# Joining the two halves of a running maximum before the transposes, and spreading the maxima's three parts with two products

## The diff under test

The two halves (b) of the running maximum are joined by one `tensor_tensor` with max on VectorE, after the last pair of a node tile and ahead of the transposes; TensorE turns one half only (H transposes a node tile instead of 2H, into one bank), and the reduction on VectorE reads H*128 columns instead of 2*H*128. The area of a pair in PSUM grows from 8 to 16 columns and the spread maxima take three banks from bank 5 on instead of two from bank 6 on. For 4 heads an edge tile gets two products instead of three: one of 8 columns that writes parts 0 and 1 side by side, one of 4 columns that adds part 2 to the second of them. VectorE sums the two columns with a reduction and subtracts the sum from `alpha` in an instruction of its own. Layer 2 keeps its one product of three parts an edge tile.

```diff
-BANK_Q, BANK_M = 2, 6
+BANK_Q, BANK_M = 2, 5
-SQ, SM = 32, 8
+SQ, SM = 32, 16
...
-                    parts = 1 if H > 1 else 3
+                    parts = 3 if H == 1 else 2 if bank == BANK_M else 1
...
-                    V.tensor_reduce(m, psf[:, 4 * 512:4 * 512 + 2 * H * P].rearrange("p (b h e) -> p h b e", b=2, h=H), AX.XY, ALU.max).then_inc(z_read[l], 1)
+                    V.tensor_reduce(m, ps[:, 4, 0:H * P].rearrange("p (h e) -> p h e", h=H), AX.X, ALU.max).then_inc(z_read[l], 1)
...
                     dve.wait_ge(m_chain[l], 2 * bnd[j + 1] + (2 * j + 3))
-                    dve.sem_inc(z_in[l], 1)
+                    V.tensor_tensor(run[:, 0, :, :], run[:, 0, :, :], run[:, 1, :, :], ALU.max).then_inc(z_in[l], 1)
...
-                    last = V.tensor_tensor(me[:, t0 * H:(t0 + n) * H].rearrange("p (i x) -> p i x", x=2 * H), al[:, t0 * H:(t0 + n) * H].rearrange("p (i x) -> p i x", x=2 * H), v, ALU.subtract)
+                    last = V.tensor_reduce(me[:, t0 * H:(t0 + n) * H].rearrange("p (t h) -> p t h", h=H), psf[:, (BANK_M * 512 + t0 * SM // 2):(BANK_M * 512 + (t0 + n) * SM // 2)].rearrange("p (t c h) -> p t h c", c=2, h=H), AX.X, ALU.add)
                 link(last)
                 dve.sem_inc(spread_read, 1)
-                if H == 1:
-                    link(V.tensor_tensor(me[:, 0:T], al[:, 0:T], me[:, 0:T], ALU.subtract))
+                link(V.tensor_tensor(me[:, 0:T * H], al[:, 0:T * H], me[:, 0:T * H], ALU.subtract))
...
                         if apart:
                             mm(o.rearrange("p (c q) -> p c q", c=3), onehot, parts[:, j, :, 0:width], start=True, stop=True)
+                            continue
+                        if 4 * width <= stride:
+
+                            o = psf[:, ds(i * stride + (bank * 512 + k // 2 * stride + k % 2 * 2 * width), 2 * width)]
+                            mm(o.rearrange("p (c q) -> p c q", c=2), onehot, parts[:, j, 0:2, 0:width], start=True, stop=False)
+                            mm(psf[:, ds(i * stride + (bank * 512 + k // 2 * stride + k % 2 * 2 * width + width), width)], onehot, parts[:, j, 2, 0:width], start=False, stop=True)
                             continue
...
-                                for b in range(2):
-                                    for h in range(H):
-                                        c = 4 * 512 + (b * H + h) * P
-                                        last = nc.tensor.transpose(psf[:, c:c + P], zw[:, n % 2, b, h, :], ident[:, :])
+                                for h in range(H):
+                                    last = nc.tensor.transpose(ps[:, 4, h * P:(h + 1) * P], zw[:, n % 2, 0, h, :], ident[:, :])
                                 last.then_inc(z_done[l], 1)
```

## The program it belongs to

```python
xr = jnp.einsum('nd,rdf->rnf', x, W)          # one projection per relation, R = 3
oi = xr[etype, dst]
oj = xr[etype, src]
alpha = jax.nn.leaky_relu(oi @ q + oj @ k, 0.2)   # per edge and head
m = jax.ops.segment_max(alpha, dst, num_segments=n_nodes)
e = jnp.exp(alpha - m[dst])
z = jax.ops.segment_sum(e, dst, num_segments=n_nodes)
a = e / (z[dst] + EPS)
out = jax.ops.segment_sum(a[:, :, None] * oj, dst, num_segments=n_nodes) + b
```

## The kernel as it stood

| | |
|---|---|
| time, median of 3 runs | 1691.57 us (1690.39 to 1694.22) |
| the profiled execution's own time | 1689.17 us |
| its span | 1686.9 us |
| TensorE busy | 1523.8 us, 90% of the span |
| VectorE busy | 946.3 us, 56% |
| POOL busy | 1039.5 us, 62% |
| ScalarE busy | 306.2 us, 18% |
| transposes of the maxima (L1221) | x100, 16.1 us busy |
| products that spread the maxima, layer 1 (L1111, 128x4) | x612, 27.7 us busy |
| products that spread the maxima, layer 2 (L1108, 128x3) | x204, 14.9 us busy |

### One profiled run, no edit

One profiled execution on the slowest core, in us unless ns is written; L12 is line 12 of the kernel. 1 busy time (PEld: TensorE's weight loads), 2 busy tenths in 40 slices (PEclk: granted clock), 3 DMA queues, 4 the chain that ended last, 5 costly groups with the idle time before them and its releaser, 6 DMA issues.

```text
span 1686.9 us, 26929 instructions
## 1 busy us (share of the span) xinstructions
PE 1523.8 (90%) x6494; PEld 892.8 (53%) x6494; DVE 946.3 (56%) x2321; ACT 306.2 (18%) x781; POOL 1039.5 (62%) x1170
## 2 busy tenths in 40 slices
PE   6888949999988999799979999967999999799997
PEld 2444525555546555466545555534555566455553
DVE  8555764454540788898868887730644444222332
ACT  2899401111110011001100013240011011000000
POOL 1688146665535587888437776615677773577674
PEclk9988979999995899888979999985899999899998
DMA  9100268887751123111148987751123122699898
GB/s 346 70 20 19 103 227 288 283 265 242 229 157 4 30 58 104 40 30 30 48 140 295 297 297 250 234 184 3 39 49 112 41 49 48 214 300 304 281 304 267
DMA packets 86507, 265.90 MB, mean 158 GB/s; under 512 B 32620, under 2 KB 32995, under 8 KB 86439
## 3 DMA queue, kind: packets, MB, share of 16 engines
q0 software_dynamic: 51840, 199.49, 38.8%
q1 hardware_dynamic: 34598, 65.57, 10.8%
HBM read 233.43 MB, written 31.57 MB: 157 GB/s over the span
## 4 chain that ended last, share of the span: by engine, by line
PE 63%; POOL 11%; ACT 8%; DVE 7%; issue 6%; DMA 3%; DVEq 1%; SPq 0%; POOLq 0%; PEldq 0%; ACTq 0%
PE ps L1203 14%; PE ps L1243 13%; PE ps L1174 13%; POOL ring L464 9%; PE ps L1245 6%; PE ps L1246 6%; PE ps L1108 3%; PE ps L1111 2%; PE ps L1128 2%; DVE stage L719 2%; ACT ring L516 2%; ACT stT L516 2%; ACT stT L515 2%; ACT ring L515 2%; PE ps L990 1%
## 5 line engine op out<-in xcount | busy, mean ns | idle before, releaser
L1203 PE MATMUL ps<-wreg,hT 128*128 128x384 f32 x1440 | 484.7, 499 | 7.4 <-PEq L1196 6.6
L464 POOL DMA_INDIRECT ring<-keys,idxr x360 | 381.3, 1059 | 173.5 <-issue 104.9
L435 POOL DMA_INDIRECT ring<-rows,idxr x304 | 299.9, 987 | 181.9 <-PEq L1231 66.4
L1203 PEld LDWEIGHTS ps<-wreg,hT 128*128 128x128 f32 x1440 | 279.7, 196 | 201.2 <-issue 21.4
L1174 PE MATMUL ps<-ring,zw 128*128 x664 | 232.5, 497 | 20.6 <-DVE zw L804 20.6
L1243 PE MATMUL ps<-ring,zw 128*128 x664 | 221.9, 493 | 12.8 <-DVE zw L967 12.7
L435 POOL DMA_INDIRECT ring<-rows,idx x152 | 148.0, 974 | 131.3 <-PE ps L1174 83.4
L901 DVE TENSOR_TENSOR hn<-hn,al 128x1024 f32 (+1 forms) x166 | 137.5, 828 | 125.3 <-POOL al L477 87.1
L1243 PEld LDWEIGHTS ps<-ring,zw 128*128 128x128 f32 x664 | 125.1, 191 | 106.2 <-issue 36.6
L965 DVE TENSOR_TENSOR ring<-ring,al x166 | 159.2, 959 | 39.2 <-SPq L358 21.9
L1174 PEld LDWEIGHTS ps<-ring,zw 128*128 128x128 f32 x664 | 114.2, 191 | 93.5 <-issue 49.6
(11 more groups left out here) (181 smaller groups left out, 1453.4 us busy)
## 6 DMA issues: line engine op xcount, KB each, us to landing
wreg<-in_L_gnn_W SPq DMA_DIRECT2D x11, 2304.0 KB, 10.5
rows<-stage SPq DMA_DIRECT2D x30, 386.0 KB, 2.6
rows<-stage SPq DMA_DIRECT2D x30, 384.5 KB, 3.1
ring<-keys,idxr POOLq DMA_INDIRECT x360, 2.6
ring<-rows,idxr POOLq DMA_INDIRECT x304, 4.6
rows<-stT SPq DMA_DIRECT2D x10, 384.0 KB, 2.9
xs<-in_x SPq DMA_DIRECT2D x3, 1152.0 KB, 13.4
out_x<-xs SPq DMA_DIRECT2D x9, 384.0 KB
```

What stands on the lines that cost most here:

```text
L435: nc.gpsimd.indirect_dma_start(ring[:, t % (2 * RING), 0:WIDTH[l]], None, rows[l], bass.IndirectOffsetOnAxis(idx[:, t:t + 1], 0)).then_inc ...
L464: nc.gpsimd.indirect_dma_start(kb[:, n % KSEMS, t % KB, 0:4], None, keys[l], bass.IndirectOffsetOnAxis(idxr[:, t:t + 1], 0)).then_inc(k_in ...
L1203: last = mm(ps[:, 2 * (nt % 2) + h, 0:HALF], hT[:, k, nt * P:(nt + 1) * P], wreg[:, r % 2, k, h * HALF:(h + 1) * HALF], start=(k == 0), st ...
```

## On the chip

The edit cost 0.54% of the run time.

The changed kernel takes 1700.6 us (median of 10 runs, 1695.76 to 1704.61) against 1691.08 us for the kernel before beside it: a ratio of 1.0054, 95% interval 1.0042 to 1.0065, so 9.5 us slower. The profiled execution took 1701.53 us, its span is 1699.7 us against 1686.9 us.

The account below looks back on a forecast made before the run. Layer 1's projection stage was taken as led by POOL's key gathers, not TensorE; layer 2 as bound by TensorE. Terms -0.5 + 0.7 + 1.8 - 1.3 + 0.4 = +1.1 us, plus 0.3 semaphores: +1.4, so 1693 us, range 1688.5 to 1699.5.

Parts of the forecast that it names:

- the spread's pace: Spread of layer 1: something per edge tile costs, about 0.16 us, not the number of products; dropping one of three saves nothing.
- a second address costs 0.07 us: Spread of layer 1: one more register operation per edge tile, so an iteration grows by 0.9 us where it isn't prefetched.
- strongest way to slower: Spread: each second address costs 0.16 us, iterations grow 1.9 us, TensorE uses up 3 us slack, rest enters tail: 1699 us.
- earlier iterations are paid for by the transposes saved: Layer 1: saved transposes pay for iterations ahead of the tail; only the tail's two iterations count, +1.8 us.
- The join, predicted near 0: VectorE: joining 512 columns costs about half of 1.22 us, which the halved reduction gives back: near 0.
- The longer sum at the end: VectorE, end of layer 1's stage: three reductions over 1,440 columns take about 1.7 us against 0.97 us, +0.7 us.
- Layer 2, predicted -1.3 us: Layer 2, bound by TensorE: ten transposes fewer at 0.13 us or more give -1.3 us.
- The 0.4 us: Layer 2: a third bank to open and two more reductions give back about 0.4 us.
- the 0.3 us for semaphores: Semaphore time at the last joins, about 0.3 us, added to the sum of +1.1 us.

## Afterwards

### Why the prediction missed

The main cause: in the loop that spreads the maxima each distinct output address made from the loop's register costs TensorE about 0.13 us, and the number of products costs next to nothing. The change removed one product of three for an edge tile (128 edges) and gave one of the two left an address of its own. The period of an iteration of 12 edge tiles went from 2.36 to 3.95 us, the projection stage of layer 1 from 304.8 to 315.0 us, and the kernel from 1691.08 to 1700.6 us. With the two products set to one address and nothing else undone, it was 2.37 us and the kernel took 1694.14 us beside 1694.64 us of the kernel before; with three products at two addresses it was 3.95 us and the kernel 0.53% slower, as with the change (0.54%).

That it is the register operation which costs, and not the writing to a second place, is inferred: each edge tile has two such operations in the trace instead of one, and where TensorE had its instructions queued ahead, edge tiles with two addresses followed each other in 0.05 us. No run wrote to two addresses that need no register. The clock isn't the cause of the longer iterations: with the join alone they took 2.37 us at a granted clock of 0.50 of full speed (717 to 724 us), and in the kernel before 2.37 us at 0.86 (717.4 to 719.8 us).

Point by point:

- The prediction said that the spread's pace is set by something per edge tile and not by the number of products. This was right for all iterations but the first of a node tile (128 nodes and their edges): products at one address follow each other in 0.04 us. In a first iteration that TensorE had queued ahead, the products did count: 36 of them, three to an address, took 1.2 us and 24, two to an address, 0.8 us.
- It said that a second address costs 0.07 us, the length of one register operation in the trace, so 0.9 us an iteration. This step failed, and it is the term that was sized wrong. The iteration grew by 1.58 us, which is 0.13 us an address: the operation's own length in the trace, 46 to 79 ns, is only part of what the queue loses by it. The kernel before already showed a nearer price: 0.15 to 0.16 us for an edge tile with one operation, whatever it held of products. The prediction had that price, but kept it for its strongest way to slower.
- It said that earlier iterations are paid for by the transposes saved, and that only two iterations of the tail count, +1.8 us. This failed with it. The tail, from the last transposes on, grew by 3.7 us, and 6.5 us were lost ahead of it. The spreads grew by 17.9 us in all, and the projections between them took 3.0 us more, against 4.4 us of transposes saved and 5.7 us of waits. So TensorE stopped waiting on VectorE at the end and became the engine that sets the end of the stage, +10.2 us; in the middle VectorE waited 5.3 us for a transpose where it had not waited before. Slack of 3 us at one wait was a small reserve against an addition in every node tile ahead of it.
- The 3.0 us on the projections are a lower clock. In the 18 us after the spread of the first node tile the granted clock was 0.84 of full speed, where before it was 0.91; a block of 48 projection products took 18.3 to 18.5 us four times after the change, against 15.7 to 18.6 us before. This term was not in the sum. That the second address brings it is not shown: with the join alone and the short iterations the same projections took 105.3 us and the clock behind the first spread was 0.83, with both products at one address 102.4 us and 0.92, with three products at two addresses 103.9 us.
- The join, predicted near 0 on VectorE: 0.69 us, and 0.68 us of the reduction left of 1.22 us, so 0.15 us more a node tile. With join and halved transposes alone the kernel took 1690.15 us, ratio 0.9975 (0.9958 to 0.9993).
- The longer sum at the end, predicted +0.7 us: 1.78 us instead of 0.97 us. From the end of the spread to the first aggregation product it was 1.0 us more, subtraction included.
- Layer 2, predicted -1.3 us with 0.4 us given back: its stage measured 256.4 us instead of 256.3 us; with the join alone 255.2 us. The ten transposes fewer did save 1.1 us (2.2 to 1.1 us by their starts), the spreads took 0.5 us less, and the third bank cost 0.2 us. But the projections took 237.8 us instead of 236.3, 0.8 us of it in the first 240 products, which are the same in both kernels and run ahead of any transpose of that layer, at a granted clock of 0.97 instead of 0.98. One profile each doesn't say whether that comes back in other executions. The 0.4 us, and the 0.3 us for semaphores in the sum, were worked out from no row.

The named way to slower, a full 0.16 us an address with TensorE using up its slack and carrying the rest into the tail, at 1699 us, is what happened in kind, at 0.13 us an address; 1700.6 us lies 1.1 us above the range. At this smaller price the stage alone lost 10.2 us, where that way gave 7.4 us for the whole kernel; so it, too, carried too little of the node tiles ahead into the end.

The granted clock in the stretch of the first spread, columns as in the windows view (us, busy time of PE, PEld, DVE, ACT, POOL, granted clock, DMA share, GB/s), kernel before and kernel after:

```profile
714.00:726.00 12.00, 9.70 (x182) 9.05 (x182) 10.74 (x18) 0.16 (x1) 9.76 (x12) 0.71 0.14 34
```

```profile
712.00:732.00 20.00, 17.67 (x124) 12.79 (x124) 17.94 (x30) 0.00 (x0) 16.43 (x16) 0.55 0.11 21
732.00:750.00 18.00, 17.93 (x49) 10.37 (x49) 16.20 (x26) 1.75 (x3) 14.34 (x16) 0.84 0.12 24
```

A mean of 0.55 means that the array ran nearly all of the 20 us of the longer spread at the lower of its two levels, 1.2 GHz, and 0.84 that it stayed there for a part of the projections after it. TensorE had been busy with short products in a slow stream just before. The shorter spread of the kernel with the join alone had 0.52, and 0.83 behind it, so the rows don't tie the clock to the length of the spread. The Trainium skill, page "TensorE: Matmul & The Clock Gate", section "What's actually happening", says that the lower level is the default and that activity releases it; the rise from 0.55 in the spread to 0.84 in the dense projections behind it agrees, while the spread itself stayed at 0.55 although TensorE shows as busy for 17.67 of its 20.00 us.

### What to carry to other kernels

In a loop with register addresses count the distinct addresses, not the products: operands that can share one address, if need be with a part of zeros, cost next to nothing more, and each further address costs 0.13 us here wherever the queue isn't filled ahead. Where it is, the products count: an edge tile took 0.08 us with three and 0.05 us with two. Before a change adds work to an engine that waits, add up its waits in that stage, between the points where it must meet the others, and price the addition at its upper estimate; here 5.7 us of waits stood against 17.9 us. When one part of a change helps and another hurts, as the join and the second address do here, they should be timed apart.

### What the runs showed of the hardware

TensorE's products with 4, 8 or 12 columns run at three speeds, by what stands in front of them. Behind projections, where the queue had been filled ahead, 10 edge tiles of an iteration followed each other in 0.05 us with two products at two addresses (they start from 750.97 to 751.43 us of the kernel after), and then in 0.28 us; with both products at one address all 12 did. Behind the same address they follow in 0.04 us. With a new address they follow in 0.12 to 0.16 us. So the first iteration of a node tile behind projections was nearly as short after the change, 1.3 us against 1.2 us, and the later ones were not, 3.95 us against 2.36 us; the cost lies in node tiles with more than one iteration and in the tail. The Trainium skill, page "Perfetto Trace Analysis", section "Sequencer Loop", says that a sequencer pushes engine instructions into a queue and executes control instructions itself, in microcode. This agrees: the records on the queue's own track (PEldq) were 204 or 408 with the addresses, and the pace followed them and not the 408 or 612 products.
